# ScalarE moves its own thresholds, GpSimd masks before it ends rows, and the last row block is copied as 112 and 15 rows

## The diff under test

ScalarE computes the new threshold with five 128 x 1 operations of its own per level (and two more per block for the goal); GpSimd no longer takes part. ScalarE's ten passes of a round are spread from q = 0 to 5 (`PASS_AT`). GpSimd's round is `keep` first, then the end of the rows. In `any_flag` the answer is read behind the mask pass, which so runs before the branch is decided (and once more if the branch is taken); VectorE's wait for `xnA_made` moves ahead of the flag. `new_rows_of_Xf` is written at the end of the round before. SyncE's stores and loads of finished rows move from q = 1 to q = 2. All transfers of the last block are issued as two, 112 and 15 rows.

```
+    TAIL_PARTS = [(a, b) for a, b in ((0, TAIL // 16 * 16), (TAIL // 16 * 16, TAIL)) if b > a]
+    PASS_AT = (0, 1, 1, 2, 3, 3, 4, 4, 5, 5)
...
-            sp.dma_start(XBf[0:TAIL, T - 1, :], x[full:N, :]).then_inc(x_in[2], 16)
+            for a, b in TAIL_PARTS:
+                sp.dma_start(XBf[a:b, T - 1, :], x[full + a:full + b, :]).then_inc(x_in[2], 16)
...
-                    sp.dma_start(AD[0:TAIL, 0:N], adj[full:N, :]).then_inc(adj_in, 16)
+                    for a, b in TAIL_PARTS:
+                        sp.dma_start(AD[a:b, 0:N], adj[full + a:full + b, :]).then_inc(adj_in, 16)
...
-                    sp.dma_start(out[full:N, :], x_rows[0:TAIL, :]).then_inc(out_stored, 16)
+                    for a, b in TAIL_PARTS:
+                        sp.dma_start(out[full + a:full + b, :], x_rows[a:b, :]).then_inc(out_stored, 16)
...
-                if q == 1 and 3 <= p <= T + 1:
+                if q == 2 and 3 <= p <= T + 1:
                     store_out(p - 3)
                     load_z(1, p - 2)
                     load_x(p - 2)
...
-            for p in range(T + 2):
-                for k in range(LEVELS):
-                    if p + 2 < T:
-                        move_t(p + 2, k)
-                    if k == 0 and p >= 2:
-                        finish_scale(p - 2)
-                    if k == 1 and p >= 2:
-                        finish_rows(p - 2)
+            for p in range(T + 1):
                 if p + 1 < T:
                     keep(p + 1)
+                if p >= 1:
+                    finish(p - 1)
...
+            def double_goal(n):
+                par = n % 2
+                act.drain()
+                nc.scalar.activation(need, S_part[par][1], ACT.Copy, scale=2 * P_TOP)
+                act.drain()
+                nc.scalar.activation(goal2[par], S_part[par][0], ACT.Identity, bias=need, scale=2 * P_TOP)
+
+            def above_pass(n, k):
                 e, par = E[1][n % 3][:, 0:N], n % 2
                 if k == 0:
-                    act.wait_ge(exp_made, 2 * (T + n + 1))
-                else:
-                    act.wait_ge(t_moved, (n - 1) * LEVELS + k)
-                nc.scalar.activation(unread[:, :], e, ACT.Sign, bias=minus_t[par], accum_out=signs[par]).then_inc(signs_made, 1)
+                    double_goal(n)
                 act.drain()
-                nc.scalar.activation(unread[:, :], e, ACT.Relu, bias=minus_t[par], accum_out=above_t[par]).then_inc(above_made, 1)
+                nc.scalar.activation(need, minus_t[par], ACT.Identity, bias=goal2[par], scale=float(N))
+                nc.scalar.activation(unread[:, :], e, ACT.Sign, bias=minus_t[par], accum_out=signs[par])
+
+            def mass_pass(n, k):
+
+                e, par, step_up = E[1][n % 3][:, 0:N], n % 2, ratio(k + 1)
+                act.drain()
+                nc.scalar.activation(unread[:, :], e, ACT.Relu, bias=minus_t[par], accum_out=above_t[par])
+                act.drain()
+                nc.scalar.activation(short, signs[par], ACT.Identity, bias=need, scale=minus_t[par])
+                act.drain()
+                nc.scalar.activation(side, above_t[par], ACT.Sign, bias=short, scale=-2.0)
+                act.drain()
+                nc.scalar.activation(factor, side, ACT.Identity, bias=middle[k], scale=-(step_up - 1 / step_up) / 2)
+                act.drain()
+                moved = nc.scalar.activation(minus_t[par], minus_t[par], ACT.Copy, scale=factor)
+                if k == LEVELS - 1:
+                    moved.then_inc(t_moved, 1)
...
-                nc.vector.tensor_reduce(flag_i[0:1, :], four, AX.X, ALU.max)
-                dve.drain()
+                last = nc.vector.tensor_reduce(flag_i[0:1, :], four, AX.X, ALU.max)
+                if then is None:
+                    dve.drain()
+                else:
+                    number, work = then
+                    last.then_inc(checked, 1)
+                    work()
+                    dve.wait_ge(checked, number)
                 return dve.value_load(flag_i[0:1, 0:1], min_val=0, max_val=1)
...
-                settle_counts(e, i % 2, 1)
-                flag_kept(e)
-                if i >= 2:
-                    dve.wait_ge(xnA_made, T + i - 1)
-                else:
-                    dve.wait_ge(xnA_made, T)
-                nc.vector.reciprocal(rinv[i % 2], c["kept"])
+                count_equals(e)
+                dve.wait_ge(xnA_made, T + max(0, i - 1))
+
+                def kept():
+                    flag_kept(e)
+                    nc.vector.reciprocal(rinv[i % 2], c["kept"])
+
+                with dve.If(any_flag((i + 1, kept)) != 0):
+                    dve.drain()
+                    narrow_or_all(e, i % 2, 1)
+                    kept()
+                    dve.drain()
+                with dve.Else():
+                    dve.drain()
                 dve.drain().then_inc(flagged_made, 1)
```

More of the change, by code:

```diff
@@ L144, in build_top_p_gnn @@
         mx8 = cols[:, 36:36 + NCH]
-        more_cols = sb("more_cols", [P, 24], f32)
+        more_cols = sb("more_cols", [P, 28], f32)
         S_part = [[more_cols[:, 2 * i + h:2 * i + h + 1] for h in range(2)] for i in range(2)]
-        above_t, signs, minus_t, pool_goal = [[more_cols[:, 4 + 2 * k + i:5 + 2 * k + i] for i in range(2)] for k in range(4)]
-        pool_mass, pool_up = [more_cols[:, 12 + k:13 + k] for k in range(2)]
+        above_t, signs, minus_t, goal2 = [[more_cols[:, 4 + 2 * k + i:5 + 2 * k + i] for i in range(2)] for k in range(4)]
+        need, short = [more_cols[:, 12 + k:13 + k] for k in range(2)]
         adj_part = [more_cols[:, 14 + h:15 + h] for h in range(2)]
         var_y, root_y, tmp_y, seed_y = [more_cols[:, 16 + k:17 + k] for k in range(4)]
+        side, factor = [more_cols[:, 20 + k:21 + k] for k in range(2)]
+        middle = [more_cols[:, 22 + k:23 + k] for k in range(LEVELS)]
         halving = sb("halving", [P, ALL_PASSES], f32)
@@ L428, in _ @@
                     nc.gpsimd.tensor_tensor(XB[:, n, D:2 * D], XN[0][:, :], XB[:, n, 0:D], ALU.subtract).then_inc(lo_made, 1)
[L430 to L444, removed]
             def keep(n):
@@ L662, in _ @@
             for k in range(LEVELS):
-                level(1, k)
+                above_pass(1, k)
+                mass_pass(1, k)
             for h in range(2):
                 exp(1, 2, h)
+            new_rows_of_Xf(1, 0)
             for t in range((T + 1) * NG):
@@ L680, in _ @@
                     take_xT(T + x_number(1, "R", p))
+                    if p + 1 < T:
+                        new_rows_of_Xf(1, p + 1)
                 if p + 2 < T:
@@ L684, in _ @@
                         exp(1, p + 2, 1)
-                    if 1 <= q <= LEVELS:
-                        level(p + 2, q - 1)
+                    for u in range(2 * LEVELS):
+                        if PASS_AT[u] == q:
+                            (mass_pass if u % 2 else above_pass)(p + 2, u // 2)
         @block.vector
@@ L694, in _ @@
                 nc.vector.memset(halving[:, k:k + 1], ratio(k, WHOLE_SPAN))
+            for k in range(LEVELS):
+                nc.vector.memset(middle[k], (ratio(k + 1) + 1 / ratio(k + 1)) / 2)
             nc.vector.memset(flags[:, :], 0.0)
@@ L847, in count_equals, with any_flag @@
                 dve.drain()
-            def any_flag():
+            def any_flag(then=None):
                 c = col
@@ L988, in search1 @@
                 else:
-                    dve.wait_ge(t_moved, i * LEVELS)
+                    dve.wait_ge(t_moved, i)
                     nc.vector.tensor_scalar(c["t"], minus_t[i % 2], -1.0, None, ALU.mult)
```

35 lines of the change are left out of this document (12 added, 23 removed).

## The computation

```
h = maximum(layernorm(x), 0)
R = (adj + I) / rowsum(adj + I);  Xf = Xa = h;  Z = 0
for s in range(2):
    logits = (Xa @ W1) @ W2 @ (Xa @ W3).T
    A  = softmax over the largest logits of each row, just enough of them to hold 0.9 of the row's softmax mass
    Xf = R @ Xf
    Xa = A @ Xa
    Z  = Z + Xf @ U1[s] + Xa @ U2[s]
out = x + layernorm(h + Z) * gamma + beta
```

## The kernel as it stood

| what | value |
|---|---|
| median of three runs | 3657.5 us (3642.35 to 3659.9) |
| the profiled execution's own time | 3643.89 us |
| its span, first to last instruction | 3641.6 us |
| busy: PE / DVE / ACT / POOL | 2965.7 / 2558.5 / 1897.4 / 1395.0 us |
| the same as shares | 81% / 70% / 52% / 38% |
| mean granted TensorE clock | 0.915 of full speed |

### Its profile

How to read it: one execution, slowest core, us unless ns; L and a number is a source line. 1 busy time by engine, 2 the same in 40 slices (tenths; PEclk the granted TensorE clock), 3 DMA queues, 4 the chain that set the end, 5 groups by cost and what they waited for, 6 DMA issues and landing times.

```text
span 3641.6 us, 42870 instructions
## 1 busy us (share of the span) xinstructions
PE 2965.7 (81%) x13600; PEld 1489.9 (41%) x13650; DVE 2558.5 (70%) x5216; ACT 1897.4 (52%) x2556; POOL 1395.0 (38%) x1390
## 2 busy tenths in 40 slices
PE   3559993999999999993746588889888888888885
PEld 3325551555555555552413243434333343333442
DVE  4477677776767767773277887878878777787871
ACT  3525451454444544442245476766676676666731
POOL 3302110121111211111024276666756666666653
PEclk7879996999999999997878799999999999999997
DMA  5302121121221212211140122222222222222221
GB/s 172 103 34 92 67 81 41 61 96 59 90 86 66 96 59 89 88 62 45 34 154 28 39 75 78 75 78 64 81 70 72 81 72 70 70 75 78 71 71 55
DMA packets 150727, 271.32 MB, mean 75 GB/s; under 512 B 28821, under 2 KB 48789, under 8 KB 147090
## 3 DMA queue, kind: packets, MB, share of 16 engines
q1 hardware_dynamic: 150416, 267.89, 22.4%
HBM read 188.60 MB, written 79.23 MB: 74 GB/s over the span
## 4 chain that ended last, share of the span: by engine, by line
POOLq 15%; issue 12%; POOL 9%; DVE 6%; PE 5%; ACT 2%; DVEq 1%; DMA 1%; SPq 0%; ACTq 0%
POOLq L441 3%; POOLq L438 3%; POOLq L443 2%; POOL E L451 2%; POOL xah L477 2%; DVE masked L754 2%; POOLq L476 2%; POOLq L467 2%; POOLq L459 1%; PE pL L1088 1%; POOL zt L473 1%; POOLq L469 1%; POOL more_cols L444 1%; DVE masked L836 1%; POOL more_cols L435 1%
## 5 line engine op out<-in xcount | busy, mean ns | idle before, releaser
L585 ACT ACTIVATE ring<-pT 128x512 f16<-128x512 f32 (+1 forms) x546 | 308.7, 565 | 928.2 <-PE pT L1098 869.9
L754 DVE SCALAR_TENSOR_TENSOR masked<-E,cols 128x3327 bf16<-128x3327 f32 x166 | 615.9, 3710 | 70.7 <-POOL E L451 36.4
L1112 PE MATMUL pA<-XA,ring 128*128 128x512 f16 x1352 | 536.1, 396 | 78.9 <-ACT XN L602 78.9
L1113 PE MATMUL pA<-XA,ring 128*128 128x512 f16 x1352 | 533.6, 395 | 0.0
L1114 PE MATMUL pA<-XA,ring 128*128 128x512 f16 x1352 | 531.2, 393 | 0.0
L422 POOL TENSOR_TENSOR xah<-XN,xah 128x512 f16<-128x512 f32 x26 | 98.0, 3768 | 836.5 <-ACT XN L602 836.5
L1098 PE MATMUL pT<-ident,E 128*128 128x128 f32 x1144 | 185.4, 283 | 267.6 <-ACT ring L591 148.7
L1049 PE MATMUL pZ<-U,xT 128*128 128x512 f32 x832 | 376.9, 596 | 3.5 <-DMA U<-in_L_gnn_U_dram 2.8
L572 ACT ACTIVATE unread<-E,more_cols 128x3327 uint8<-128x3327 f32 x85 | 261.1, 3071 | 227.3 <-POOL more_cols L444 227.2
L1088 PE MATMUL pL<-K,qs 128*128 128x512 bf16 (+1 forms) x1042 | 254.3, 378 | 151.5 <-DVE E L743 116.2
L591 ACT ACTIVATE ring<-pT 128x512 f16<-128x512 f32 (+1 forms) x546 | 309.5, 567 | 0.0
(11 more groups left out here) (194 smaller groups left out, 5714.7 us busy)
## 6 DMA issues: line engine op xcount, KB each, us to landing
U<-in_L_gnn_U_dram SPq DMA_DIRECT2D x54, 1024.0 KB, 5.2
AD<-in_adj_dram SPq DMA_DIRECT2D x25, 1663.5 KB
rt_dram<-ring SPq DMA_DIRECT2D x156, 256.0 KB, 2.3
U<-rt_dram SPq DMA_DIRECT2D x156, 256.0 KB, 2.6
zt<-h_plus_z SPq DMA_DIRECT2D x52, 256.0 KB, 2.7
h_plus_z<-XN SPq DMA_DIRECT2D x26, 256.0 KB, 2.3
xa_next<-xah SPq DMA_DIRECT2D x26, 256.0 KB, 2.0
h_plus_z<-zt SPq DMA_DIRECT2D x26, 256.0 KB, 2.3
```

The source lines that it names most:

```text
L585: nc.scalar.activation(ring[slot][:, 0:m, 0:P], pT[c % 2][:, 0:m, :], ACT.Copy).then_inc(hi_made, 1)
L754: nc.vector.scalar_tensor_tensor(out=choice[:, 0:N], in0=e, scalar=c["t"], in1=e, op0=ALU.is_gt, op1=ALU.mult, accum_out=c["mass"])
L1112: nc.tensor.matmul(acc[:, :], w[:, 0:P], xhi, start=(b == 0), stop=False)
L1113: nc.tensor.matmul(acc[:, :], w[:, 0:P], xlo, start=False, stop=False)
```

## Timing with the edit

Run time went down by 8.3%.

The changed kernel takes **3349.8 us** (median of 4, 3346.2 to 3354.7), the kernel before 3654.6 on the same chip: a ratio of 0.917, 95% interval 0.914 to 0.920. Its profiled execution took 3349.1, with a span of 3347.1 us against 3641.6.

The account below looks back on a forecast made before the run. The prediction took a ring of VectorE's search, GpSimd's lateness and `keep` as the bound. Gains of 197 (rounds), 1 (rounds ahead), 53 (block), 7 (head) and 15 (end) sum to 273; 3643.9 - 273 = 3371 us, given as 3370, range 3325 to 3440.

Parts of the forecast that it names:

- The round, 55.8: Step two's steady rounds: 64.35 us falls to 55.8, VectorE's 54.6 plus 1.2 for engines waiting; 197 us gained.
- the ring: Step two's rounds: VectorE's search, GpSimd's lateness, `keep` and VectorE's search again bound the kernel, at 64.35 us a round.
- ScalarE's share: Step two's rounds: at most 44 us busy plus 9.9 for 27 added small operations, so 54 us.
- The flag behind the mask: Round's end on VectorE: flag read and branch, 4.87 us, hide behind the 3.7 us mask pass; 0.07 stays.
- Rounds ahead, 1: Rounds before the steady part: same waits lost, but one makes its mask twice, 6.8 us more; about 1 us gained.
- block, 53: Last `adj` block, moved as 112 and 15 rows: 53 us gained, between 46 and 56.7.
- Head, 7: Kernel's start: one engine's slow transfer tail goes, 5 to 7 us, at most 9; 7 us gained.
- End, 15: Kernel's end: earlier x rows give 6.1 us, a faster last store 9.4; 15 us gained, between 12 and 17.
- A: Rival: flag's read or branch stall stays on the path, some 2.2 us in each of 25 rounds; 3425 us, chance 0.13.
- B: Rival: ScalarE becomes the bound, its waits for TensorE not absorbed; 61.2 us a round, 3494 us, chance 0.07.
- C: Rival: slower, small operations as dear on ScalarE as on GpSimd; 73.7 us a round, 3782 us, chance 0.04.
- D: Rival: split transfers do not spread, 112 rows no faster than 127, only rounds gain; 3445 us, chance 0.05.

Follow-up runs that it names:

- c4: Changed kernel with one more drained one-column ScalarE operation in each level, five in a round; 3395.4 us.
- c5: Changed kernel with two more drained one-column ScalarE operations in each level; 3424.6 us.
- e1: Changed kernel with less ScalarE work: a block's exponential in one instruction, one small operation and two drains less for the first goal; 3332.2 us.
- a2: Changed kernel with the flag read ahead of the mask pass again, as before the change; 3402.9 us.
- c2: Changed kernel with VectorE making the comparison that opens the count twice in each search of step two; 3408.7 us.
- d1: Changed kernel with both one more small ScalarE operation in each level and VectorE's count comparison made twice; 3401.4 us.

## Afterwards

### Why the prediction was right and where it was wrong

**The round, 55.8; it is 54.67.** GpSimd's order of work was the loss, as the ring had it. But the step that made VectorE's ring, at 54.6, the bound failed, and that its sum is nearly the measured time is luck. Two of its parts are off and cancel: the next pass starts 10.07 us after the reciprocal, not 8.94, since the logits are late; and from that pass on it takes 44.68, not 50.49 - 4.80 = 45.69, since GpSimd no longer stretches the first pass (3.69, not 4.67). What sets the round is ScalarE's chain with TensorE's logits behind it, as c4, c5 and e1 show. VectorE's own chain is worked out, not measured, at 57.38 - 3.27 = 54.1, and is no longer than e1's 53.99 where the logits come earlier. The 1.2 us for three engines that wait for one another were not needed: the doses act on the longer of the two chains and hardly add. ScalarE's share was estimated at 54 and sized well: its busy time rose by 167.5 us, 7.6 in each of 22 rounds, before drains.

**The flag behind the mask** was taken as hidden, 0.07 staying; that is what the changed kernel shows. Taken alone it was worth less than a2's 2.71, because of the two-round ring, which the prediction did not see.

**Rounds ahead, 1; block, 53.** 0.8 and 53.7, with 51.9 and 51.3 in the runs. The last `add_eye` waits 1.20 us. The Trainium skill's page "DMA: Bandwidth & Descriptors", section "Why a DMA increments its semaphore by 16 and not by 1", would give 56 here, with 15 engines for 15 rows; the three measured sums lie 2 to 5 us below it. No run here shows how many engines took the 15 rows, but it was not one alone: they landed 9.1 us after their issue and 1.6 us behind the 112, where the prediction had 7.7 us behind them for one engine.

**Head, 7; the profile gives -2.2.** The step that failed in this execution is "The rows that follow are paced by their own stores, so the shift stays". The single engine's tail is gone, as forecast. The DMA rate of the changed kernel over 0 to 50 us, as the earlier trace rows:

```profile
GB/s 0 0 54 362 349 310 303 347 408 398 390 388 388 387 388 385 387 347 317 410 405 352 387 387 390 385 400 219 16 210 0 0 0 0 0 66 52 210 39 39
```

VectorE goes on at 35.43 instead of 44.66, 9.2 us earlier. Then the time is given back, here in a stretch with TensorE at its lower clock level throughout (granted 0.50, that is 1.2 of 2.4 GHz), where the kernel before had 0.79:

```profile
130.00:150.00 20.00, 10.77 (x40) 8.84 (x40) 1.64 (x6) 10.63 (x28) 7.20 (x14) 0.50 0.25 72
```

VectorE took up the first logits at 162.80, before at 161.47. But this scatters. In 11 profiled executions with the split that point lies between 150.4 and 162.8 (mean 156.0), in the three without it at 161.5, 170.9 and 172.4 (mean 168.3), and from there to the 25th `add_eye` all need 1443 to 1446 us. So the head gains some 12 us in the mean, more than the 7, and the two executions compared were the latest and the earliest of their kinds. The granted clock up to that point (0.67 to 0.89) does not put them in order; what does is open.

**End, 15; it is 19.5.** Mechanism right, size low. The x rows gave 6.1 (16.2 to 10.1 from the end of the statistics to that of the last sum), the last store 10.2 instead of 9.4, and 3.2 come from a part not counted: from the last `keep` to the statistics it is 53.6 us instead of 56.8.

**Rivals.** A did not happen in the changed kernel, but c2 shows its gap, up to 3.1 us, with an instruction transfer in it. B did happen as a mechanism, at 54.67 instead of 61.2: its 7.3 us of waits for TensorE shrank to 2.2, for the reason given against it. C is out: ScalarE's small operations, by groups as the earlier trace rows, took 0.20 to 0.39 us; two of them:

```profile
L570 ACT ACTIVATE more_cols<-more_cols 128x1 f32<-128x1 f32 x110 | 42.5, 387 | 7.6
...
L572 ACT ACTIVATE more_cols<-more_cols 128x1 f32<-128x1 f32 x110 | 32.4, 294 | 7.5
```

D is out by the 1.20 us.

### What to carry to other kernels

A sum that meets the time does not prove the bound: put a small dose on each engine, alone and then together, and see which doses show and whether they add. What a cut is worth depends on the ring that it lies in; 3.3 us of VectorE gave 1.7 a round beside a late GpSimd and 2.7 without. Small dependent steps may be worth moving to the engine that makes their inputs, if their price there is bounded by a row, and waits for an engine that follows one's own work should not be counted as spare time. Where a gap behind a branch has no releaser, look for instruction transfers in it.

### What the runs showed of the hardware

GpSimd's 128 x 1 operation on L459 takes 0.34 us at the end, when VectorE is idle (the row at 3336.66 above), and in the changed kernel's rounds, as a group:

```profile
L459 POOL TENSOR_SCALAR more_cols<-more_cols 128x1 f32<-128x1 f32 x92 | 181.9, 1977 | 15.8 <-issue 15.8
```

1.98 us in the mean, for the same work. ScalarE's operation with two columns as operands beside its input (L570) takes 0.387 us, its neighbour with one 0.294.

The jump behind a flag that is not set is hidden behind 3.7 us of queued work in the changed kernel and costs up to 3.1 us beyond it in c2, with the same VectorE program free of it in most rounds of d1. The Trainium skill, "Advanced Engine Details and Errata", section "ISA Cache", has room for two blocks of 256 instructions; a miss at the jump fits the gaps and the instruction transfers in them. d1 shows that the place of the code is not all of it: with the same VectorE program the transfers came earlier there, beside less data traffic.
